# Cross attention of a perceiver block: the exponential's bias on GpSimd, value pieces begun a quarter sooner, and another order of the turned quarters

## Chip, core and metric

The kernel runs on one core of a Trainium2 chip. The metric is the device time of one execution in microseconds (us). Before the change the median of three runs is 582.21 us (581.89 to 582.91).

## What is computed

A block of three parts on 256 latent rows of width 512: cross attention to 4096 context rows, self attention with low-rank projections and rotary parts, and a gated feed-forward with ternary weights and a Hadamard transform. The change lies in the cross attention, which in short is:

```python
q = layernorm(x) @ Wq + bq                      # 16 heads of 32
k, v = (ctx @ Wkv + bkv)                        # 4096 rows each
q, k = fq_sym(q * scale, -1), fq_sym(k, -1)     # per row, 127 steps
v = fq_sym(v, axis=2)                           # per column of a head, over all 4096 rows
p = softmax(q @ k.T); p = fq_unsigned(p, -1)    # 255 steps of the row's maximum
x = x + (p @ v) @ Wp + bp
```

## The kernel before

The code is written engine by engine: TensorE (PE), VectorE (DVE), ScalarE (ACT), GpSimd (POOL) and the DMA queue of SyncE (SP) each have a list of instructions in a fixed order, and semaphores join them. An engine works off its list in order, so an instruction that waits holds back all behind it.

**Units and slots.** A unit is one head with one half (128) of the latent rows: 32 units. The 16 heads lie in four groups of four heads; a group has eight units. The cross attention runs in 34 slots `s`; in slot `s` the scores of unit `s` are made, the exponential of unit `s-1` is taken, and the probabilities of unit `s-2` meet the values. Work of three units is thus open at a time.

**A unit's path.** TensorE makes the scores in four passes of 1024 context rows (`scores`, L616), alternating between two pairs of PSUM banks, 0-1 and 2-3. VectorE multiplies each pass by the key scales of the head, which a DMA brings into a ring of five buffers, and takes the maximum of it (`scale_scores`, L1107, a custom instruction of L1122). After the fourth pass it takes the maximum of the four maxima (`score_max`, L1128) and makes of it the bias of the exponential (`exp_bias`, L1132: one multiply-add on one element per partition). ScalarE takes the exponential of all 4096 scores and rounds to 16 bits (`exponentials`, L1526). TensorE turns the result in four quarters of 1024, eight 128x128 transposes each (`turn_p`, L635); a quarter lands in PSUM bank 4 or 5 and is copied to SBUF by VectorE (quarter 2) or ScalarE (0, 1 and 3) (`store_pT`, L1138 and L1533). Then TensorE multiplies it with the values (`values`, L646).

**Banks 4 and 5.** All turned quarters, of probabilities and of values, use these two banks in turn, in the order in which `turns` (L390) lists them. Before a quarter is turned, `free(bank)` waits until the copy of the quarter before last is done.

**Values of the next group.** While a group's heads are worked, TensorE projects the values of the next one, one piece of 512 context rows per slot, into bank 7: `project_values` (L594) in four quarters of three matmuls (k = 0 to 3), placed between the other steps of the slot. ScalarE stores the piece, unscaled and with its bias, in `v32` (`store_projected_values`, L1517); VectorE takes its absolute maximum (`max_values`, L1088). Slots 1 to 24 have a piece; the first group's pieces are made before and in slot 0.

**Turning slots.** The first two slots of a group (s = 1 and 2, 9 and 10, 17 and 18, 25 and 26) are its `half` 0 and 1 (`values_turned_in`, L384). In half 0 VectorE takes the last piece's maximum and makes the group's scale (`scale_values`, L1094); GpSimd rounds the group's values in four parts of 1024 (L1450); TensorE turns them (`turn_values`, L606), quarters 0 and 1 in half 0, 2 and 3 in half 1; VectorE copies quarters 0 and 2, ScalarE 1 and 3 (`store_values`, L1100 and L1539). The first values product of the new group waits for quarters 0 and 1, the third for 2 and 3.

In TensorE's list the last third of a slot stands as (L774 to L794):

```python
project(piece, [2]); values(s-2, 2)
if half == 0 and group: turn_values(group, 0)
turn_p(s-1, 0)
project(piece, [3]); values(s-2, 3)
if half == 0: turn_values(group, 1 if group else 0)
turn_p(s-1, 1)
if s == 1: turn_values(group, 1)
```

In VectorE's list a half-0 slot stands as: pass 0, maximum of the last piece, scale chain, pass 1, quarter 2 of `turn_p`, pass 2, copy of value quarter 0, pass 3, `score_max`, `exp_bias`.

GpSimd's list in the cross attention is the four groups' roundings, then the scaling of the projection weights `wp_sb` (L1456) and the bias on the residual (L1458). The key scales of later heads stand in SP's queue (L443 to L464) behind a wait for the last piece and the loads of `xr`, `wp` and `bp`.

Of the kernel before, what the change touches and what calls it, by code (L numbers as in the profile page):

```python
# [13 lines left out]
ALU = mybir.AluOpType  # L14
# [6 lines left out]
QT = N // P  # L21
M = 4096
KC = D // P
H, HD = 16, 32
G = 4
# [4 lines left out]
UNITS = H * QT  # L30
SCW = 1024
NCH = M // SCW
# [15 lines left out]
def build(nc, x, ctxT, wk, wv, bk, bvT, wq, bq, wp, bp, wdq, wuq, wqr, wdkv, wuk, wkr, wuv, wo,  # L48
          wg, wu, wd, ident, identb, cosT, sinT, had, out):
    with ExitStack() as es:  # L50
# [339 lines left out]
        def turns(s):  # L390

            g, half = values_turned_in(s)
            out = [("p", s - 2, 2)]
            if half == 1:
                out.append(("v", g, 2))
            out.append(("p", s - 2, 3))
            out += [("v", g, 3)] if half == 1 else [("v", g, 0)] if half == 0 and g else []
            out.append(("p", s - 1, 0))
            if half == 0:
                out.append(("v", g, 1 if g else 0))  # L400
            out.append(("p", s - 1, 1))
            if half == 0 and not g:
                out.append(("v", g, 1))
            return [o for o in out if o[0] == "v" or 0 <= o[1] < UNITS]
# [108 lines left out]
        def _(pe):  # L513
# [92 lines left out]
            def turn_values(g, c):  # L606
                bank = turn_bank["v", g, c]
                free(bank)
                pe.wait_ge(vint, NCH * g + c + 1)
                for b in range(8):  # L610
                    last = pe.transpose(ps[:, bank, :].bitcast(BF16)[:, b * P:(b + 1) * P],
                                        v_low[:, c * SCW + b * P:c * SCW + (b + 1) * P], idb[:, :])
                last.then_inc(vtr, 1)
                read[bank] = (vsa if c % 2 else vsd, 2 * g + c // 2 + 1)
# [114 lines left out]
            for s in range(UNITS + 2):  # L729
# [5 lines left out]
                inline = steps if s else []  # L735
                if now:
                    scores(s, 0)
                    scores(s, 1)
# [4 lines left out]
                for g, j, bank in inline:  # L743
                    project_values(g, j, bank, [0])
# [14 lines left out]
                for g, j, bank in inline:  # L759
                    project_values(g, j, bank, [1])  # L760
# [12 lines left out]
                for g, j, bank in inline:  # L773
                    project_values(g, j, bank, [2])  # L774
# [4 lines left out]
                if half == 0 and group:  # L779
                    turn_values(group, 0)  # L780
                if prev:
                    turn_p(s - 1, 0)
                for g, j, bank in inline:
                    project_values(g, j, bank, [3])
# [4 lines left out]
                if half == 0:  # L789
                    turn_values(group, 1 if group else 0)  # L790
                if prev:
                    turn_p(s - 1, 1)
                if s == 1:
                    turn_values(group, 1)  # L794
                if s == FIRST_OUT + 4:
                    project_first(1, [1])
# [174 lines left out]
        def _(dve):  # L971
# [156 lines left out]
            def score_max(u):  # L1128
                dve.wait_ge(scu, (u + 1) * NCH)
                dve.tensor_reduce(mfin[:, u % 2:u % 2 + 1], smax[:, u % 2, :], AX, ALU.max).then_inc(mf, 1)  # L1130

            def exp_bias(u):  # L1132
                i = (u % QT) * H + u // QT
                dve.wait_ge(mf, u + 1)
                dve.tensor_scalar(ebias[:, u % 2:u % 2 + 1], mfin[:, u % 2:u % 2 + 1], nsq[:, i:i + 1], LN255,  # L1135
                                  ALU.mult, ALU.add).then_inc(eb, 1)
# [64 lines left out]
            for s in range(SLOT_END):  # L1201
# [9 lines left out]
                if now:  # L1211
                    scale_scores(s, 0)
                if half == 0 and s > 1:
                    for g, j, _ in last:
                        max_values(g, j)
                    scale_values(group)
                if s == FIRST_OUT + 4:
                    add_first(0)
                if now:
                    scale_scores(s, 1)  # L1220
# [10 lines left out]
                if half == 0:  # L1231
                    store_values(group, 0)
# [9 lines left out]
                if now:  # L1242
                    exp_bias(s)
# [192 lines left out]
        def _(pool):  # L1436
# [9 lines left out]
            for g in range(G):  # L1446
                pool.wait_ge(vscale, g + 1)
                for c in range(NCH):
                    part = slice(c * SCW, (c + 1) * SCW)
                    pool.tensor_scalar(v32[:, part], v32[:, part], vinv[:, g:g + 1], MAGIC, ALU.mult,  # L1450
                                       ALU.add).then_inc(vint, 1)

            pool.wait_ge(ld_wp, 32)
            pool.wait_ge(ld_xr, 16)
            for g in range(G):
                pool.tensor_scalar(wp_sb[:, g, :], wp_sb[:, g, :], sv[:, g:g + 1], 0.0, ALU.mult, ALU.add).then_inc(wpp, 1)  # L1456
            for t in range(QT):
                pool.tensor_tensor(xr[:, t, :], xr[:, t, :], bp_sb, ALU.add).then_inc(xrb, 1)  # L1458

        @block.scalar  # L1460
        def _(act):
# [119 lines left out]
            for s in range(UNITS + 2):  # L1581
# [15 lines left out]
                if half == 1:  # L1597
                    store_values(group, 3)
                if prev:
                    store_pT(s - 1, 0)  # L1600
                if s:
                    for g, j, bank in steps:
                        store_projected_values(g, j, bank)
                if half == 0 and group:
                    store_values(group, 1)
                if prev:
                    store_pT(s - 1, 1)
                if s == 1:
                    store_values(group, 1)
# [163 lines left out]
```

## Time and profile before

| | us |
|---|---|
| median of three runs | 582.21 |
| lowest, highest run | 581.89, 582.91 |
| span of the profiled execution | 582.8 |
| TensorE busy | 531.9 (91%) |
| VectorE busy | 457.6 (79%) |
| ScalarE busy | 364.7 (63%) |
| GpSimd busy | 28.4 (5%) |

The files give no time of the profiled execution other than its span. Shares of busy time are means over stages with different limits: the cross attention with its 34 slots lies from about 130 to 371 us of the span. In lists in order of time a row has its start, its length, engine, line, operation, shapes and the number of instructions merged in it; a bracket gives the idle time before it and who ended that. A matmul's length contains the way through the array, so the next row starts before it ends, and the pace is read from start to start.

### The profile page before, as it was taken

Reading aid. Unit: us, or ns where it says so; the run is one execution under the profiler, and the core shown is the slowest. Engines: PE = TensorE matmul, PEld = TensorE weight load, DVE = VectorE, ACT = ScalarE, POOL = GpSimd, SP = SyncE. Lnnn points to the kernel's source line nnn. Section 1 sums busy time; section 2 is a strip of 40 time slices with the busy share of each in tenths; the row PEclk is TensorE's granted clock in tenths of the full one; section 3 lists DMA queues with packets and bytes.
Section 4 is the critical chain, followed back from the end, with each engine's and each line's share of the span. In section 5 each row is a group of like instructions: output and inputs, shape, how many; then the busy total and the mean of one; then the engine's idle time right before and its main releaser. Section 6 shows DMA issues by size and latency. Waiting matters only on the chain. (4 is left out here: it accounts for less than half of the span.)

```text
span 582.8 us, 10649 instructions
## 1 busy us (share of the span) xinstructions
PE 531.9 (91%) x4283; PEld 333.8 (57%) x4286; DVE 457.6 (79%) x858; ACT 364.7 (63%) x431; POOL 28.4 (5%) x28
## 2 busy tenths in 40 slices
PE   3999999999899999999998788699999899996995
PEld 2444555543566656665665565488884565652582
DVE  2599999966899989998999797401593889878995
ACT  5624656464799889988998788400343753586342
POOL 0300000000300200030005100000000000000000
PEclk9999999999999999999998788899999999997999
DMA  8723300042345435553556459603938204300000
GB/s 319 264 74 87 130 1 1 0 142 85 119 148 182 165 107 176 166 168 112 160 177 241 170 165 432 265 1 95 319 163 341 106 0 180 111 0 0 2 2 36
DMA packets 20145, 78.84 MB, mean 135 GB/s; under 512 B 2176, under 2 KB 3200, under 8 KB 16896
## 3 DMA queue, kind: packets, MB, share of 16 engines
q1 hardware_dynamic: 20096, 78.16, 37.8%
q8 instruction: 34, 0.56, 0.4%
q14 instruction: 15, 0.12, 0.1%
HBM read 75.27 MB, written 0.79 MB: 131 GB/s over the span
## 5 line engine op out<-in xcount | busy, mean ns | idle before, releaser
L1122 DVE CUSTOM_DVE_ANT_0 arena<-ps,arena 128x1024 f32<-128x1024 f32 x128 | 152.5, 1220 | 16.2 <-issue 7.7
L1530 ACT ACTIVATE arena<-arena,small 128x4096 int16<-128x4096 f32 x32 | 121.5, 3798 | 2.5 <-DVE small L1135 2.4
L600 PE MATMUL ps<-arena 128*128 128x512 f16 x384 | 100.1, 380 | 0.0
L641 PE MATMUL ps<-small,arena 128*128 128x128 bf16 x1024 | 81.7, 225 | 8.1 <-DVE arena L1142 4.8
L566 PE MATMUL ps<-arena 128*128 128x512 f16 x384 | 85.2, 379 | 1.2 <-DVE arena L1053 1.2
L641 PEld LDWEIGHTS ps<-small,arena 128*128 128x128 bf16 x1024 | 61.1, 100 | 17.8 <-issue 6.9
L1537 ACT ACTIVATE arena<-ps 128x512 int32<-128x512 int32 x96 | 56.9, 593 | 21.7 <-PE ps L641 21.3
L815 PE MATMUL ps<-arena 128*128 128x256 f32 (+1 forms) x288 | 67.3, 397 | 0.7 <-ACT arena L1619 0.7
L815 PEld LDWEIGHTS ps<-arena 128*128 128x128 f32 x288 | 55.7, 194 | 11.8 <-issue 3.3
L566 PEld LDWEIGHTS ps<-arena 128*128 128x128 f16 x384 | 37.2, 98 | 43.6 <-issue 1.5
L657 PEld LDWEIGHTS ps<-arena 128*128 128x128 f16 x1024 | 43.0, 97 | 30.1 <-issue 8.2
L600 PEld LDWEIGHTS ps<-arena 128*128 128x128 f16 x384 | 31.2, 98 | 33.1 <-issue 11.8
L630 PE MATMUL ps<-arena 32*128 32x512 bf16 x256 | 39.9, 400 | 7.7 <-DVE small L1122 6.9
L657 PE MATMUL ps<-arena 128*128 128x32 f16 x1024 | 45.7, 177 | 1.1 <-issue 0.6
L1502 ACT ACTIVATE arena<-arena,small 128x2048 f16<-128x2048 f32 x10 | 19.9, 2002 | 42.2 <-DVE small L1036 37.1
L1275 DVE COPY arena<-ps 128x512 f32<-128x512 f32 x13 | 9.0, 692 | 36.8 <-PE ps L815 36.4
L1630 ACT ACTIVATE arena<-ps 128x512 f32<-128x512 f32 x13 | 7.8, 597 | 45.1 <-PE ps L815 45.1
L1523 ACT ACTIVATE arena<-ps,small 128x512 f32<-128x512 f32 x32 | 24.6, 776 | 10.2 <-PE ps L600 7.3
L1450 POOL TENSOR_SCALAR arena<-arena,small 128x1024 f32<-128x1024 f32 x16 | 17.7, 1126 | 270.1 <-DVE small L1098 270.1
L874 PE MATMUL ps<-arena 128*128 128x512 f32 x64 | 30.1, 595 | 0.0
L1044 DVE SCALAR_TENSOR_TENSOR arena<-arena,small 128x2048 f16<-128x2048 f32 x10 | 23.7, 2375 | 7.2 <-ACT arena L1502 7.2
L1091 DVE TENSOR_REDUCE small<-arena 128x1 f32<-128x512 f32 x32 | 21.5, 677 | 4.8 <-ACT arena L1523 4.8
(172 smaller groups left out, 729.5 us busy)
## 6 DMA issues: line engine op xcount, KB each, us to landing
arena<-key_scales SPq DMA_DIRECT2D x64, 512.0 KB, 5.0
arena<-in_ctxT SPq DMA_DIRECT2D x8, 1024.0 KB, 6.8
arena<-in_wg SPq DMA_DIRECT2D x4, 1024.0 KB, 7.2
arena<-in_wo SPq DMA_DIRECT2D x2, 2048.0 KB, 11.6
arena<-in_wu SPq DMA_DIRECT2D x4, 1024.0 KB, 6.9
arena<-in_wd SPq DMA_DIRECT2D x4, 1024.0 KB, 5.8
arena<-in_wuq SPq DMA_DIRECT2D x1, 3072.0 KB, 24.9
arena<-in_wkr SPq DMA_DIRECT2D x1, 2048.0 KB, 13.9
```

Of the source, the lines that this page charges most:

```text
L566: last = pe.matmul(ps[:, c, :], ctx16[cpart][:, k, tok], wk16[wpart][:, k, :], start=(k == 0 and i == 0), stop=(k == KC - 1 and i == 2))
L600: last = pe.matmul(ps[:, bank, :], wv16[wpart][:, k, g * P:(g + 1) * P], ctx16[cpart][:, k, tok], start=(k == 0 and i == 0), stop=(k == KC ...
L630: last = pe.matmul(ps[:, 2 * (n % 2) + a, :], qT4[row, h, t * P:(t + 1) * P], kT[row, h, 4 * r:4 * r + 4, :].rearrange("p a b -> p (a b)") ...
L641: last = pe.transpose(ps[:, bank, :].bitcast(BF16)[:, b * P:(b + 1) * P], p16[u % 2][:, (8 * q + b) * P:(8 * q + b + 1) * P].bitcast(BF16) ...
L657: last = pe.matmul(ps[:, 6, 0:HD], pT[:, b, :], vI[:, tile, r:r + HD], start=(b == 0), stop=(b == 31))
L815: last = pe.matmul(ps[:, n % 6, b * width:(b + 1) * width], lhs(k), rhs(k), start=(k == 0), stop=(k == kc - 1))
L874: pe.matmul(ps[:, 6 + t, :], oT2[:, h, t * P:(t + 1) * P], wo_sb[:, h, :], start=(h == 0), stop=(h == NH - 1)).then_inc(wo2, 1)
L1044: dve.scalar_tensor_tensor(low, src, xscale[:, e:e + 1], high, ALU.mult, ALU.subtract).then_inc(xlo, 1)
L1122: dve.tensor_tensor_reduce(sc[:, u % 2, i * SCW:(i + 1) * SCW], ps[:, 2 * (n % 2):2 * (n % 2) + 2, :].rearrange("p a b -> p (a b)"), skb[: ...
L1523: act.activation(v32[:, j * TOK:(j + 1) * TOK], ps[:, bank, :], ACT.Identity, scale=unscale_v[:, j:j + 1], bias=bv_sb[:, g:g + 1]).then_in ...
L1530: act.activation(p16[u % 2], sc[:, u % 2, :], ACT.Exp, bias=ebias[:, u % 2:u % 2 + 1], scale=sq[:, i:i + 1], accum_out=rsum[:, u:u + 1]).t ...
L1537: act.activation(pT_quarter(q), ps[:, turn_bank["p", u, q], :].bitcast(I32), ACT.Copy).then_inc(tact, 1)
```

## The change

The bias is made by GpSimd, which now goes through the units: in a half-0 slot three roundings, the bias, the fourth rounding. VectorE's `score_max` gets a wait for the bias of two units earlier. In TensorE's list the first quarter of a slot's piece (k = 0) is placed at the end of the slot before. In half 0 turned value quarter 0 stands behind `turn_p(s-1, 0)` and the fourth values product, and quarter 1 behind `turn_p(s-1, 1)`. ScalarE copies value quarters 0 and 3, VectorE 1 and 2; ScalarE stores the piece ahead of `store_pT(s-1, 0)` except in half 0. VectorE's maximum and scale chain in half 0 move behind the second score pass, and its copy of value quarter 1 stands behind the first pass of half 1. On GpSimd the scaling of the projection weights moves behind the bias of unit 27, the two additions behind those of units 28 and 29.

```diff
@@ turns
-            out += [("v", g, 3)] if half == 1 else [("v", g, 0)] if half == 0 and g else []
+            if half == 1:
+                out.append(("v", g, 3))
             out.append(("p", s - 1, 0))
             if half == 0:
-                out.append(("v", g, 1 if g else 0))
+                out.append(("v", g, 0))
             out.append(("p", s - 1, 1))
-            if half == 0 and not g:
+            if half == 0:
                 out.append(("v", g, 1))
@@ turn_values
-                read[bank] = (vsa if c % 2 else vsd, 2 * g + c // 2 + 1)
+                read[bank] = (vsa if c in (0, 3) else vsd, 2 * g + c // 2 + 1)
@@ tensor, slot loop
+                following = value_steps(s + 1)
...
-                    project_values(g, j, bank, [0])
+                    project_values(g, j, bank, [1])
...
-                    project_values(g, j, bank, [1])
+                    project_values(g, j, bank, [2])
...
-                    project_values(g, j, bank, [2])
+                    project_values(g, j, bank, [3])
                 if late:
                     values(s - 2, 2)
-                if half == 0 and group:
-                    turn_values(group, 0)
                 if prev:
                     turn_p(s - 1, 0)
-                for g, j, bank in inline:
-                    project_values(g, j, bank, [3])
                 if late:
                     values(s - 2, 3)
                 if half == 0:
-                    turn_values(group, 1 if group else 0)
+                    turn_values(group, 0)
                 if prev:
                     turn_p(s - 1, 1)
-                if s == 1:
+                if half == 0:
                     turn_values(group, 1)
+                for g, j, bank in following:
+                    project_values(g, j, bank, [0])
@@ vector
             def score_max(u):
                 dve.wait_ge(scu, (u + 1) * NCH)
+                if u >= 2:
+                    dve.wait_ge(eb, u - 1)
-            def exp_bias(u):
...
                 if now:
                     scale_scores(s, 0)
+                if half == 1:
+                    store_values(group, 1)
+                if s == FIRST_OUT + 4:
+                    add_first(0)
+                if now:
+                    scale_scores(s, 1)
                 if half == 0 and s > 1:
                     for g, j, _ in last:
                         max_values(g, j)
                     scale_values(group)
-                if s == FIRST_OUT + 4:
-                    add_first(0)
-                if now:
-                    scale_scores(s, 1)
...
                     scale_scores(s, 2)
-                if half == 0:
-                    store_values(group, 0)
...
-                if now:
-                    exp_bias(s)
@@ gpsimd
+            for u in range(UNITS):
+                group, half = values_turned_in(u)
+                if half == 0:
+                    for c in range(NCH - 1):
+                        round_values(group, c)
+                exp_bias(u)
+                if half == 0:
+                    round_values(group, NCH - 1)
+                if u == FIRST_OUT:
+                    pool.wait_ge(ld_wp, 32)
+                    for g in range(G):
+                        pool.tensor_scalar(wp_sb[:, g, :], wp_sb[:, g, :], sv[:, g:g + 1], 0.0, ALU.mult,
+                                           ALU.add).then_inc(wpp, 1)
+                elif u in (FIRST_OUT + 1, FIRST_OUT + 2):
+                    t = u - FIRST_OUT - 1
+                    pool.wait_ge(ld_xr, 16)
+                    pool.tensor_tensor(xr[:, t, :], xr[:, t, :], bp_sb, ALU.add).then_inc(xrb, 1)
@@ scalar, slot loop
+                early = steps if s and half != 0 else []
+                for g, j, bank in early:
+                    store_projected_values(g, j, bank)
                 if prev:
                     store_pT(s - 1, 0)
-                if s:
+                if half == 0:
                     for g, j, bank in steps:
                         store_projected_values(g, j, bank)
-                if half == 0 and group:
-                    store_values(group, 1)
+                    store_values(group, 0)
                 if prev:
                     store_pT(s - 1, 1)
-                if s == 1:
-                    store_values(group, 1)
```

`exp_bias` and `round_values` on GpSimd are the former instructions of VectorE and GpSimd with their waits; the bias also waits for the exponential of two units earlier.

## Rows read from the trace of the kernel before

**Rows 1.** List in order of time, TensorE, an ordinary slot; bracket: idle before.

```profile
227.84 0.39 PE L630 MATMUL ps<-arena 32*128 32x512 bf16 x4
228.16 0.62 PE L641 MATMUL ps<-small,arena 128*128 128x128 bf16 x8
228.62 0.81 PE L600 MATMUL ps<-arena 128*128 128x512 f16 x3
229.27 0.35 PE L657 MATMUL ps<-arena 128*128 128x32 f16 x8
229.47 0.61 PE L641 MATMUL ps<-small,arena 128*128 128x128 bf16 x8
230.01 0.39 PE L630 MATMUL ps<-arena 32*128 32x512 bf16 x2
```

**Rows 2.** List in order of time, ScalarE, the same slot.

```profile
228.45 3.80 ACT L1530 ACTIVATE arena<-arena,small 128x4096 int16<-128x4096 f32 x1
...
233.10 0.60 ACT L1537 ACTIVATE arena<-ps 128x512 int32<-128x512 int32 x1 [0.28 <-PE ps L641]
...
234.91 3.80 ACT L1530 ACTIVATE arena<-arena,small 128x4096 int16<-128x4096 f32 x1
```

**Rows 3.** List in order of time, VectorE, the same slot: maximum and bias.

```profile
233.66 0.16 DVE L1130 TENSOR_REDUCE small<-small 128x1 f32<-128x4 f32 x1
...
234.33 0.20 DVE L1135 TENSOR_SCALAR small<-small 128x1 f32<-128x1 f32 x1
```

**Rows 4.** List in order of time, TensorE, the second group's turning slots.

```profile
197.72 0.39 PE L630 MATMUL ps<-arena 32*128 32x512 bf16 x4
...
201.91 0.39 PE L630 MATMUL ps<-arena 32*128 32x512 bf16 x2 [0.68 <-DVE small L1122]
...
209.39 0.62 PE L641 MATMUL ps<-small,arena 128*128 128x128 bf16 x8 [0.89 <-DVE arena L1142]
...
214.92 0.39 PE L630 MATMUL ps<-arena 32*128 32x512 bf16 x4
```

**Rows 5.** List in order of time, TensorE, first and last scores of the third group's pair.

```profile
253.66 0.39 PE L630 MATMUL ps<-arena 32*128 32x512 bf16 x4
...
271.32 0.39 PE L630 MATMUL ps<-arena 32*128 32x512 bf16 x4
```

**Rows 6.** List in order of time, GpSimd: roundings of 1024, projection weights of 512.

```profile
200.76 4.43 POOL L1450 TENSOR_SCALAR arena<-arena,small 128x1024 f32<-128x1024 f32 x4 [50.05 <-DVE small L1098]
...
317.48 2.71 POOL L1456 TENSOR_SCALAR arena<-arena,small 128x512 f32<-128x512 f32 x4
```

**Rows 7.** List in order of time, VectorE, the second group's half-0 slot.

```profile
198.25 1.22 DVE L1122 CUSTOM_DVE_ANT_0 arena<-ps,arena 128x1024 f32<-128x1024 f32 x1
...
199.40 0.68 DVE L1091 TENSOR_REDUCE small<-arena 128x1 f32<-128x512 f32 x1
...
200.50 0.17 DVE L1098 RECIPROCAL small<-small 128x1 f32<-128x1 f32 x1
200.62 1.23 DVE L1122 CUSTOM_DVE_ANT_0 arena<-ps,arena 128x1024 f32<-128x1024 f32 x1
...
201.77 0.69 DVE L1142 COPY arena<-ps 128x512 int32<-128x512 int32 x1
```

**Rows 8.** List in order of time, ScalarE, the same slot: stores of quarter, piece, values.

```profile
204.18 0.60 ACT L1537 ACTIVATE arena<-ps 128x512 int32<-128x512 int32 x1 [1.47 <-PE ps L641]
204.83 0.78 ACT L1523 ACTIVATE arena<-ps,small 128x512 f32<-128x512 f32 x1
205.51 1.01 ACT L1543 ACTIVATE arena<-ps 128x1024 f16<-128x1024 int16 x1
```

**Rows 9.** List in order of time, VectorE, first pass of the fourth group's half-1 slot.

```profile
319.15 1.22 DVE L1122 CUSTOM_DVE_ANT_0 arena<-ps,arena 128x1024 f32<-128x1024 f32 x1 [0.88 <-DMA arena<-key_scales]
```

**Rows 10.** Windows: second and fourth pair; busy us by engine, PEclk: granted clock.

```profile
198.00:216.00 18.00, 15.98 (x214) 10.54 (x211) 15.62 (x35) 15.00 (x16) 4.43 (x4) 1.00 0.34 117
310.00:330.00 20.00, 15.34 (x207) 11.42 (x204) 16.00 (x38) 15.01 (x15) 9.57 (x10) 0.74 0.59 224
```

More of the change, by code:

```diff
@@ L1129, in score_max @@
                 dve.wait_ge(scu, (u + 1) * NCH)
+                if u >= 2:
+                    dve.wait_ge(eb, u - 1)
                 dve.tensor_reduce(mfin[:, u % 2:u % 2 + 1], smax[:, u % 2, :], AX, ALU.max).then_inc(mf, 1)
-            def exp_bias(u):
[L1133 to L1136, printed above, removed]
             def store_pT(u, q):
@@ L1444, in _, with exp_bias, round_values @@
             bias_queries()
-            for g in range(G):
-                pool.wait_ge(vscale, g + 1)
[L1448 to L1458, printed above, removed]
+            def exp_bias(u):
+                i = (u % QT) * H + u // QT
+                pool.wait_ge(mf, u + 1)
+                if u >= 2:
+                    pool.wait_ge(ex, u - 1)
+                pool.tensor_scalar(ebias[:, u % 2:u % 2 + 1], mfin[:, u % 2:u % 2 + 1], nsq[:, i:i + 1], LN255,
+                                   ALU.mult, ALU.add).then_inc(eb, 1)
+            def round_values(g, c):
+                pool.wait_ge(vscale, g + 1)
+                part = slice(c * SCW, (c + 1) * SCW)
+                pool.tensor_scalar(v32[:, part], v32[:, part], vinv[:, g:g + 1], MAGIC, ALU.mult,
+                                   ALU.add).then_inc(vint, 1)
+            for u in range(UNITS):
[15 more added lines that the diff above has]
+                    pool.tensor_tensor(xr[:, t, :], xr[:, t, :], bp_sb, ALU.add).then_inc(xrb, 1)
         @block.scalar
```

## Prediction

> **What bounds the kernel now.** I read the busy shares by window first, then TensorE's list in order of time, then the other engines beside it. The share of busy time is no guide here: in the ordinary slots of the cross attention TensorE, ScalarE and VectorE are all nearly full, and only the order in time says which one paces.
>
> *Ordinary slots* (one piece of values, no turned values). TensorE goes from step to step with no idle time in its list. Its steps, start to start [rows 1]: scores .32, a turned quarter .46, a quarter of a value piece .65, a values product .20, and .54 for a turned quarter with scores behind it, so a change to scores costs about .10. ScalarE waits only 0.28 a slot, for a turned quarter, and its exponentials are 6.46 us apart [rows 2]. So TensorE sets 6.46 a slot. VectorE's bias (0.20) ends 0.71 after the maximum ended [rows 3], and 0.38 before the exponential that uses it starts (234.53 against 234.91, [rows 2, 3]): nobody waits for it.
>
> *Turning slots* (two per group of heads; the pair of the second group starts at 197.72 and ends at 214.92). TensorE's own work is two slots and four turned value quarters, which are the same eight transposes as a turned quarter, some .45 each: 2 x 6.46 + 1.80 = 14.7. The pair takes 17.20, so some 2.5 is waiting: 0.68 for a score pass of VectorE and 0.89 for its copy of a quarter are the largest idle rows [rows 4]. The third group's pair takes 17.66 [rows 5].
>
> **The change part by part.** One profiled execution gives all durations; its span is 582.8, 0.6 above the median of the runs (582.21), and the files give no other time for it. I sum against the span and take off 0.6.
>
> *Bias to GpSimd.* The trace has no GpSimd instruction of one element. Four roundings of 1,024 take 4.43 and four of 512 take 2.71 [rows 6]: 1.11 and 0.68 each, 0.43 per 512, hence 0.25 at no elements. Bounds: nothing and 0.68. I take 0.25, what the two rows give at the size in question. GpSimd starts 0.09 after VectorE's reciprocal ends (200.67 to 200.76 [rows 6, 7]); I allow 0.17 for the way to ScalarE, twice that. The bias is then ready 0.51 after the maximum instead of 0.71. It saves 0.20 of VectorE's time in a slot that TensorE paces, so nothing. If it took 0.68, ScalarE's store of the piece would come late for the next piece's first quarter, which now stands at the slot's end. From an exponential over the quarter's store, the piece's store, that first quarter and the next scores to VectorE's maximum (four passes 4.60, a copy 0.60, the maximum 0.28) and the bias of the next-but-one exponential is 3.78 + .65 + .84 + .75 + .53 + 5.48 + .26 + .68 = 12.97, 6.49 a slot: 18 ordinary slots lose 0.03 each. Bounds 0 and +0.6; I take 0. The added waits are on work of two units earlier (VectorE's maximum on that bias, GpSimd's bias on that exponential), done a slot before: 0.
>
> GpSimd and VectorE might also hold each other up. The trace shows GpSimd rounding from 200.76 on while VectorE's score pass of 200.62 takes 1.23 [rows 6, 7], the time of its neighbour at 198.25. The Trainium skill (SBUF — State Buffer, section "SBUF: two separate sides") says that a GpSimd instruction and a VectorE one that uses both SBUF read ports exclude each other for their whole length. By that rule, were the piece's maximum (0.68) such an instruction, the bias would wait for it, the same path would take 6.62 a slot, and 18 slots would lose some 3 us. The trace gives no sign of that, and I put in 0.
>
> *Piece begun a quarter sooner.* The quarter (.65) moves from after the next slot's first scores to before them. TensorE's sum per slot is the same. But VectorE's first score pass starts 0.53 after TensorE's first scores (198.25 against 197.72 [rows 4, 7]), so VectorE now starts each slot about 0.65 later against TensorE's work. In ordinary slots that slack is free. ScalarE now stores the piece ahead of the first turned quarter; it had 0.28 to spare [rows 2]: 0. The first slot grows by .65 and the last piece's slot gives it back: 0.
>
> *Half-0 turning slot, walked from its first scores (T = 0).* TensorE alone reaches the third values product at .32 + .44 + .65 + .20 + .54 + .32 + .65 + .29 + .32 + .65 = 4.38. VectorE: pass at .53, second at 1.68, done 2.83; piece maximum and scale chain 1.22 (199.40 to 200.62), then the quarter's copy 0.69 and 0.06 to TensorE: 4.80 [rows 7]. TensorE waits 0.42. The old 0.68 before the last scores is gone, since the chain has moved behind the second pass. GpSimd's first rounding runs from about 4.2 to 5.3, in time; the bias stands behind three of them, ready at 7.8, and ScalarE comes to its exponential at 8.3. Then: turned quarter at 5.00, values 5.44, turned value quarter 0 at 5.64, next turned quarter 6.08. That one needs the bank that ScalarE empties: turned by 5.61, stored 0.60 later: 6.30, a wait of 0.22. **The step that decides** is turned value quarter 1, ready at 6.74. With two quarters turned alternately into two banks, and the two value quarters now second and fourth of the four that stand last, it uses the bank of value quarter 0, which ScalarE (not VectorE as before) must copy, and ScalarE does so after a store of the quarter and the store of the piece: 5.64 + .65 + .68 + 1.01 [rows 8] + .06 = 8.05. TensorE waits 1.31. Behind it in TensorE's queue stand the next piece's first quarter and the next slot's scores, and VectorE and GpSimd sit idle for those. The quarter ends the slot at 8.05 + .44 + .75 = 9.24.
>
> *Half-1 slot (T = 0 again).* VectorE: pass .53 to 1.68, its new copy of value quarter 1 to 2.36; the first values product of the new head needs it at 1.41 and waits 1.0. Second pass to 3.43, copy of the quarter to 4.11; the last quarter of the old unit needs the bank of it, free at 4.17, but TensorE is there at 3.05: 1.1 wait. Before it was 0.89 [rows 4]; the added copy stands in the queue ahead of it. Value quarter 3's store by ScalarE ends 7.53, 0.2 late for the third values product. The slot ends near 9.6.
>
> The pair: 9.24 + 9.6 = 18.8 against 17.20: **+1.6** in the second group; against 17.66 [rows 5] **+1.2** in the third. The first group has the same order, so I take +1.6. In the fourth group there are no pieces left. There VectorE waits 0.88 for key scales [rows 9], queued behind loads that wait for the last piece; that piece now ends about .65 sooner, so up to 0.88 goes, while the extra copy and the bank stay. Bounds -0.9 and +1.6; I take 0. The five slots after it lose VectorE's 0.20 of bias: from -1.0 to 0; ScalarE's exponential and stores stand next in line, so 0. Projection weights and residual move later on GpSimd, to slots 27 to 29: 2.71 [rows 6] and two additions, first needed two slots later, hidden by those slots; without that cover 2.71 and the additions. No DMA is moved.
>
> Sum: 1.6 + 1.6 + 1.2 + 0 = **+4.4**. 582.8 + 4.4 - 0.6 = **586.6**. The stage after the cross attention needs its result, so it passes the delay on.
>
> **The rivals.**
> *TensorE's clock falls too.* In the second group's pair the granted clock is 1.00, in the fourth's 0.74 [rows 10], after TensorE had waited for the score pass behind the scale chain, and again behind the key scales; the levels are 2.4 and 1.2 GHz, so 0.52 of 20 us was at the lower one. My walk puts gaps of 1.31, 1.0 and 1.1 close together, against 0.68 and 0.89 [rows 4] in the pair that kept its clock. If each of three pairs got what the fourth has, 10.4 us at half clock, the most it could cost is 5.2 each; with TensorE waiting much of it anyway I take 2, so +2 to +6: 588.6 to 592.6. The Trainium skill (TensorE: Matmul & The Clock Gate, "A second HAM failure mode: psum-queue depth-cycling") says that short idles between groups, from cycling through PSUM banks, make the clock swing between its two levels; by that rule this rival holds. The trace bears it out only in the fourth pair.
>
> *Faster: TensorE is not held at value quarter 1.* If ScalarE's copy of value quarter 0 came by about 6.7 in place of 8.05 (its store of the piece or of the quarter sooner than I have it), the pair keeps the gain of the moved chain. Price: the 0.68 wait in three pairs and the 0.88 of the fourth, -2.9, so 579.3. For it: VectorE sheds 0.69 of copy and 0.20 of bias in the half-0 slot. Against it: three stores in a row on ScalarE [rows 8] and one bank.
>
> *It does nothing.* TensorE paces the ordinary slots, so bias and piece buy nothing, and gains of the fourth group (-0.9 to -1.9 with the bias) cancel losses half as large as mine: about 582.2.
>
> **How the numbers follow.** Full clock as walked 0.46; clock falls 0.26; nothing 0.10; faster 0.18. Slower is 0.72. About 0.2% is what a measurement of this kernel can tell from no change. The likeliest case is 586.6; its own range, by its bounds, is 584.5 to 589. Down to 581.5 the range takes in the case of nothing and leaves out most of the faster one; up to 592.5 it takes in the clock. About 0.2 is left out.
>
> **What would show it.** In the profile after: ordinary slots still 6.46; bias rows on GpSimd near 0.25; in each half-0 slot an idle row of TensorE of about 1.3 before the second group of turned values, released by ScalarE's copy of value quarter 0; in each half-1 slot about 1.0 before a values product and 1.1 before a turned quarter, both released by VectorE; pairs of 18.8. I am wrong if the pairs fall under 17.2, if ordinary slots change, or if the bias is the releaser of an exponential.

## The result and the profile after

The kernel after takes **590.19 us** (median of 4 runs, 589.69 to 591.8). The kernel before took 582.05 us beside it (median of 4, 580.91 to 582.91): ratio 1.0139, 95% interval 1.0119 to 1.0159. The change makes the kernel 8.1 us slower. The forecast was 586.6 us, slower, in a range of 581.5 to 592.5: the sign and the range hold, the loss is nearly twice the 4.4 us of the sum.

The second group's pair of turning slots, from the scores at 199.79 to those at 218.74, in TensorE's list in order of time (start, length, then after the operation the idle time before it and what ended it):

```profile
199.79 0.40 PE L631 MATMUL ps<-arena 32*128 32x512 bf16 x4
...
204.53 0.36 PE L658 MATMUL ps<-arena 128*128 128x32 f16 x8 [0.16 <-DVE arena L1138]
...
207.84 0.62 PE L612 MATMUL ps<-small,arena 128*128 128x128 bf16 x8 [1.18 <-ACT arena L1556]
208.30 0.81 PE L601 MATMUL ps<-arena 128*128 128x512 f16 x3
209.05 0.40 PE L631 MATMUL ps<-arena 32*128 32x512 bf16 x4
...
211.51 0.35 PE L658 MATMUL ps<-arena 128*128 128x32 f16 x8 [0.87 <-issue]
...
213.21 0.62 PE L642 MATMUL ps<-small,arena 128*128 128x128 bf16 x8 [0.89 <-DVE arena L1138]
...
218.74 0.40 PE L631 MATMUL ps<-arena 32*128 32x512 bf16 x4
```

The pair is 18.95 us where it was 17.20 [rows 4]. The 0.68 before the last scores of half 0 is gone; in its place stands 1.18 before value quarter 1 (L612), ended by ScalarE's copy of value quarter 0 (L1556). The row "0.87 <-issue" is a wait too: it ends 0.1 after VectorE's copy of value quarter 1, the CAST below. ScalarE's list in order of time, of the half-0 slot, which [rows 8] showed of before:

```profile
205.39 0.60 ACT L1550 ACTIVATE arena<-ps 128x512 int32<-128x512 int32 x1 [1.28 <-PE ps L642]
206.10 0.78 ACT L1536 ACTIVATE arena<-ps,small 128x512 f32<-128x512 f32 x1
206.78 1.01 ACT L1556 ACTIVATE arena<-ps 128x1024 f16<-128x1024 int16 x1
```

VectorE's list of the half-1 slot:

```profile
209.57 1.23 DVE L1122 CUSTOM_DVE_ANT_0 arena<-ps,arena 128x1024 f32<-128x1024 f32 x1 [2.45 <-PE ps L631]
...
210.72 0.69 DVE L1104 CAST arena<-ps 128x1024 f16<-128x1024 int16 x1
211.32 1.22 DVE L1122 CUSTOM_DVE_ANT_0 arena<-ps,arena 128x1024 f32<-128x1024 f32 x1
...
212.46 0.69 DVE L1138 COPY arena<-ps 128x512 int32<-128x512 int32 x1
```

Store of a quarter, store of the piece, copy of the values: three in a row on ScalarE, and TensorE stands for the third while VectorE idles 2.45 for TensorE's next scores. In half 1 TensorE stands for the CAST (0.87), then for the COPY behind the second pass (0.89).

The fourth group, by windows of its half-0 slot, the first part of its half-1 slot and the rest of that (length, busy us of each engine, granted clock, DMA share, GB/s). The kernel after:

```profile
315.13:322.92 7.79, 4.92 (x84) 3.50 (x82) 7.07 (x18) 6.48 (x7) 3.58 (x4) 1.00 0.89 275
322.92:327.40 4.48, 1.54 (x30) 1.17 (x28) 2.53 (x4) 3.89 (x2) 1.12 (x1) 1.00 1.00 397
327.40:335.25 7.85, 6.34 (x69) 4.23 (x67) 4.59 (x11) 2.72 (x5) 0.27 (x1) 0.57 0.17 67
```

The same stretches of the kernel before:

```profile
310.67:319.06 8.39, 6.26 (x89) 4.73 (x86) 7.43 (x17) 6.38 (x8) 5.97 (x7) 0.80 0.91 336
319.06:323.50 4.44, 2.53 (x37) 1.73 (x37) 3.58 (x6) 4.41 (x4) 3.60 (x4) 0.88 0.92 372
323.50:328.65 5.15, 4.53 (x55) 3.22 (x56) 3.16 (x8) 2.20 (x5) 0.00 (x0) 0.50 0.02 4
```

Half 0 is 0.60 shorter; half 1 is 12.33 instead of 9.59. Its first pass is the row that answers to [rows 9], in VectorE's list, and the wait in it has grown from 0.88 to 2.49. The pass starts 1.95 behind the exponential with which half 1 begins, where it was 0.09; from the pass to the end of half 1 it is 10.38, where it was 9.50, and the last stretch has a low clock in both kernels (0.57 and 0.50):

```profile
324.87 1.23 DVE L1122 CUSTOM_DVE_ANT_0 arena<-ps,arena 128x1024 f32<-128x1024 f32 x1 [2.49 <-DMA arena<-key_scales]
```

TensorE stands for the copy behind that pass, as in the second group, but for longer:

```profile
326.81 0.35 PE L658 MATMUL ps<-arena 128*128 128x32 f16 x8 [2.94 <-issue]
```

The bias on GpSimd, on the page among the costliest groups (count, busy us, mean ns, idle before). In ordinary slots the exponentials stay 6.46 apart (225.15 and 231.61, then 238.06; compare [rows 2]):

```profile
L1445 POOL TENSOR_SCALAR small<-small 128x1 f32<-128x1 f32 x32 | 8.6, 268 | 284.1 <-DVE small L1132 283.7
```

Two rows of GpSimd's list in order of time:

```profile
203.96 3.32 POOL L1451 TENSOR_SCALAR arena<-arena,small 128x1024 f32<-128x1024 f32 x3 [4.29 <-DVE small L1098]
...
217.53 0.27 POOL L1445 TENSOR_SCALAR small<-small 128x1 f32<-128x1 f32 x1 [8.68 <-DVE small L1132]
```

### The profile page after: what moved, and what is told of

Read it like the earlier page. It is cut to its first block, busy times and chain, and to the rows that moved or that the text cites. A ratio compares the mean times of both kernels' runs of the same rounds, so it can differ in the third digit from the quotient of the medians.

```text
span 588.4 us, 10711 instructions
## 1 busy us (share of the span) xinstructions
PE 530.9 (90%) x4286; PEld 329.7 (56%) x4286; DVE 453.2 (77%) x826; ACT 365.9 (62%) x431; POOL 37.1 (6%) x60
## 4 chain that ended last, share of the span: by engine, by line
PE 30%; DVE 10%; issue 9%; POOL 2%; ACT 2%; POOLq 0%; ACTq 0%; DVEq 0%
PE ps L815 11%; PE ps L874 3%; PE ps L601 3%; PE ps L642 2%; PE ps L832 2%; PE ps L856 2%; PE ps L836 1%; DVE arena L311 1%; DVE arena L310 1%; PE ps L631 1%; PE ps L658 1%; PE ps L933 1%; ACT arena L1662 1%; DVE small L1314 1%; PE ps L847 1%
## 5 line engine op out<-in xcount | busy, mean ns | idle before, releaser
L567 PEld LDWEIGHTS ps<-arena 128*128 128x128 f16 x384 | 37.2, 98 | 43.6 <-issue 1.5
L658 PEld LDWEIGHTS ps<-arena 128*128 128x128 f16 x1024 | 41.5, 97 | 32.7 <-issue 14.4
L601 PEld LDWEIGHTS ps<-arena 128*128 128x128 f16 x384 | 31.3, 98 | 33.3 <-issue 11.8
L1445 POOL TENSOR_SCALAR small<-small 128x1 f32<-128x1 f32 x32 | 8.6, 268 | 284.1 <-DVE small L1132 283.7
```

The source lines that it names most:

```text
L567: last = pe.matmul(ps[:, c, :], ctx16[cpart][:, k, tok], wk16[wpart][:, k, :], start=(k == 0 and i == 0), stop=(k == KC - 1 and i == 2))
L601: last = pe.matmul(ps[:, bank, :], wv16[wpart][:, k, g * P:(g + 1) * P], ctx16[cpart][:, k, tok], start=(k == 0 and i == 0), stop=(k == KC ...
L658: last = pe.matmul(ps[:, 6, 0:HD], pT[:, b, :], vI[:, tile, r:r + HD], start=(b == 0), stop=(b == 31))
```

## Experiments

Twelve kernels, in three sets: e1 to e4, e5 to e8, e9 to e12. The kernel before was run beside each set (582.66, 582.99 and 582.67 us), and each ratio is to the kernel before of its set. One table serves all: from the starts of the exponentials in ScalarE's list of each profiled execution, the length of each group's pair (exponentials 0 to 2, 8 to 10, 16 to 18, 24 to 26) and of the stretch from exponential 26 to 31; then the median and its ratio to before. The lengths are of one execution each; the medians are of 4 to 12.

| kernel | 1st | 2nd | 3rd | 4th | 26-31 | median us | ratio, interval |
|---|---|---|---|---|---|---|---|
| before | 20.37 | 17.19 | 17.51 | 17.98 | 32.81 | 582.05 | |
| after | 23.23 | 18.95 | 18.96 | 20.12 | 31.73 | 590.19 | 1.0139 (1.0119-1.0159) |
| e1 bias alone | 21.13 | 17.22 | 17.28 | 17.17 | 32.55 | 582.19 | 0.9988 (0.9974-1.0003) |
| e2 early quarter alone | 20.63 | 17.31 | 17.31 | 18.64 | 30.64 | 584.1 | 1.003 (1.001-1.0051) |
| e3 order alone | 21.66 | 18.96 | 18.97 | 17.87 | 30.32 | 589.33 | 1.0101 (1.0072-1.013) |
| e4 after, copies swapped | 21.58 | 17.30 | 17.30 | 18.88 | 30.24 | 582.75 | 1.0002 (0.9986-1.0019) |
| e5 after, values before piece | 22.72 | 19.93 | 18.33 | 18.95 | 30.94 | 588.59 | 1.0094 (1.0072-1.0117) |
| e6 early but last piece | 20.63 | 17.30 | 17.29 | 18.16 | 32.19 | 584.92 | 1.0026 (1.0004-1.0048) |
| e7 bias, quarter first | 20.38 | 16.60 | 16.59 | 16.87 | 31.18 | 578.7 | 0.9925 (0.9908-0.9942) |
| e8 order, swap, bias, quarter first | 20.38 | 16.75 | 16.74 | 17.12 | 31.39 | 579.26 | 0.9933 (0.9913-0.9952) |
| e9 after, quarter first | 23.23 | 17.90 | 17.87 | 18.00 | 31.26 | 585.6 | 1.0051 (1.0035-1.0066) |
| e10 after, swap, quarter first | 20.45 | 16.18 | 16.18 | 17.11 | 32.44 | 579.09 | 0.994 (0.992-0.996) |
| e11 quarter first alone | 19.34 | 16.71 | 16.60 | 16.99 | 31.33 | 579.9 | 0.9949 (0.9933-0.9964) |
| e12 after, last piece in own slot | 24.50 | 20.23 | 18.96 | 18.31 | 30.66 | 592.09 | 1.0154 (1.0134-1.0174) |

Theory A: the order of the turned values, with the copy of value quarter 0 on ScalarE, carries the loss. Theory B: the bias on GpSimd does. Theory C: the early quarter does, and the later start of VectorE in each slot.

**The three parts alone.** e1 is before with the bias on GpSimd, among its roundings, and with the later scaling of the projection weights (the diffs here are cut to the lines that matter, "..." marks a gap):

```diff
-                if now:
-                    exp_bias(s)
...
+                exp_bias(u)
```

> The kernel before with the bias alone on GpSimd (with the roundings and the later projection weights interleaved as in the change). Theory A, the order of turned values carries the loss: TensorE paces the ordinary slots, so within 1 us of before; bias rows on GpSimd 0.27 us, ordinary slots 6.46 us, the second group's pair 17.2 us. Theory B, the bias behind three roundings or the way over GpSimd costs: +3 us or more, with exponentials released by GpSimd in ordinary slots.

e2 is before with the early quarter and ScalarE's earlier store of the piece:

```diff
+                for g, j, bank in following:
+                    project_values(g, j, bank, [0])
```

> The kernel before with only the value piece begun a quarter sooner and ScalarE's earlier store of the piece. Theory A: ordinary slots 6.46 us, the pairs 17.2 to 17.6 us, the whole 0 to +1.5 us. Theory C, the later start of VectorE against TensorE carries the loss: pairs near 18 us, the whole +3 us or more.

e3 is before with the new order of turned values, the copies that go with it, and the scale chain behind VectorE's second pass:

```diff
-                read[bank] = (vsa if c % 2 else vsd, 2 * g + c // 2 + 1)
+                read[bank] = (vsa if c in (0, 3) else vsd, 2 * g + c // 2 + 1)
...
-                if half == 0 and group:
-                    turn_values(group, 0)
```

> The kernel before with only the order of turned quarters and values, the copies of values dealt as in the change, and VectorE's moved scale chain; bias on VectorE, piece at its old place. Theory A: pairs 18.7 us or more with TensorE waiting 1.2 to 1.5 us for ScalarE's copy of value quarter 0 in each half-0 slot, and the whole +5 to +8 us, as the full change. Theory C: pairs under 17.8 us, the whole under +2 us.

The order alone costs 1.01%, the early quarter 0.3%, the bias nothing that can be told from no change. B falls, A holds, C is a small part. e3 shows, without early quarter or new bias, the three waits of the kernel after and pairs of 18.96 and 18.97. Its profiled execution took 585.37 us, the shortest of its six, so the rows show the waits and not the whole 1.01%. In TensorE's list:

```profile
206.42 0.62 PE L612 MATMUL ps<-small,arena 128*128 128x128 bf16 x8 [1.40 <-ACT arena L1542]
...
209.44 0.35 PE L658 MATMUL ps<-arena 128*128 128x32 f16 x8 [0.87 <-issue]
...
211.14 0.62 PE L642 MATMUL ps<-small,arena 128*128 128x128 bf16 x8 [0.81 <-DVE arena L1141]
```

**The copies swapped (e4).** The kernel after, but in half 0 VectorE copies value quarter 0, behind its third pass, and ScalarE copies quarter 1, behind its last turned quarter:

```diff
-                read[bank] = (vsa if c in (0, 3) else vsd, 2 * g + c // 2 + 1)
+                read[bank] = (vsa if c % 2 else vsd, 2 * g + c // 2 + 1)
```

> The full change with one thing put back: VectorE copies value quarter 0 in half 0 (behind the third score pass) and ScalarE quarter 1, behind its last turned quarter. Theory A: the wait for value quarter 0 falls from 1.2 to about 0.3 us, the wait of the new head's first product in half 1 vanishes, pairs 16.6 us, the whole 2 to 4 us under before (578 to 581). Theory B or C: the bias and the early quarter stay, so it stays 3 us or more over before.

The kernel is back at 582.75 us: the whole loss of the change hangs on which engine makes two copies, and where in its list. The wait of 1.18 is gone, and so is the CAST that stood in VectorE's list in half 1. The gain over before that was hoped for did not come: pairs of 17.30, not 16.6. What is late next stands in half 1, VectorE's copy of a turned quarter behind two score passes that now start later (TensorE's list):

```profile
209.29 0.62 PE L642 MATMUL ps<-small,arena 128*128 128x128 bf16 x8 [1.32 <-DVE arena L1138]
```

**Values ahead of the piece (e5).** The kernel after, with two of ScalarE's three stores in half 0 exchanged:

```diff
+                    store_values(group, 0)
                     for g, j, bank in steps:
                         store_projected_values(g, j, bank)
-                    store_values(group, 0)
```

> The kernel after, but in the half-0 slots ScalarE copies value quarter 0 ahead of storing the piece. If the copy of value quarter 0 carries the loss, TensorE's wait at value quarter 1 falls from 1.18 us by one piece store, about 0.65 us, to some 0.5 us, and part of that comes back where the next piece's first quarter waits for the piece store; the three pairs become 0.4 to 0.5 us shorter each and the whole 588 to 589.5 us, 1 to 2 us below the kernel after. If the loss lies with the early quarter or the bias, the wait may shrink but the pair keeps its 18.95 us and the whole its 590.2 us.

As A had it: the wait at value quarter 1 falls from 1.18 to 0.45, the first and third pairs are 0.51 and 0.63 shorter, the median 1.6 us lower. But the second pair is 0.98 longer, and the windows say why (columns as above):

```profile
209.00:212.00 3.00, 1.31 (x19) 0.67 (x17) 3.00 (x7) 2.36 (x2) 0.00 (x0) 1.00 0.46 182
212.00:215.00 3.00, 2.93 (x19) 1.48 (x20) 1.84 (x4) 0.60 (x1) 0.00 (x0) 0.52 0.00 0
```

TensorE was busy 1.31 of 3 us, with the waits of 0.87 and 0.89 around, and then the granted clock fell to 0.52. Against its third group's half-1 slot, which has the same waits and a clock of 1.00, this one is 1.49 longer (11.57 against 10.08). So the rival of the falling clock does occur, here in one pair of the execution.

**The early quarter (e6).** e2, but the last piece begins in its own slot as before:

```diff
-                following = value_steps(s + 1)
+                following = value_steps(s + 1) if s != SLOTS * (G - 1) - 1 else []
```

> The kernel before with the early quarter and the earlier piece store, for every piece but the last, which begins in its own slot as before. If the early quarter costs through the last piece's earlier end and with it the start of the last transfers, the issue of wp takes 0.47 us again, the key scales land about 9.7 us behind the last piece instead of 11.8 us, and the whole is 582.7 to 583.5 us. If it costs in the turning slots themselves, the whole stays at about 584 us.

The fourth pair shrinks from 18.64 to 18.16, but the whole is 584.92, no better than e2. The early quarter's 0.3% is thus not in the last piece's end; nor is it in the second and third pairs (17.3, as without it). Part of it stands in the ordinary slots. ScalarE's exponentials in e2, of the second group's half 1 and of the two slots behind it:

```profile
216.12 3.79 ACT L1531 ACTIVATE arena<-arena,small 128x4096 int16<-128x4096 f32 x1
...
222.91 3.80 ACT L1531 ACTIVATE arena<-arena,small 128x4096 int16<-128x4096 f32 x1 [0.22 <-DVE small L1136]
...
229.36 3.80 ACT L1531 ACTIVATE arena<-arena,small 128x4096 int16<-128x4096 f32 x1 [0.22 <-DVE small L1136]
```

VectorE's bias (L1136), which stands in its list behind the maximum of the piece, now ends last: all 18 exponentials of e2's ordinary slots wait 0.22 to 0.23 for it, and 17 of e6's wait at least 0.22. The first ordinary slot of each group is 6.78 or 6.79 long where it was 6.46, 1.0 us in the three groups; the others stay 6.46. In the kernel after, where GpSimd makes the bias, no ordinary exponential waits for it and that first slot is 6.45 or 6.46. So the bias on GpSimd, worth nothing alone, does away with a wait that the early quarter makes. What that is worth in the median was not measured (no kernel has these two parts alone), and the rest of the 0.3% is not placed.

**The turned quarter first (e7, e11, e9).** VectorE copies the turned quarter ahead of its second score pass in half 1. e7 is this with the bias on GpSimd, e11 this alone on the kernel before, e9 this on the kernel after:

```diff
+                if late and half == 1:
+                    store_pT(s - 2, 2)
                 if now:
                     scale_scores(s, 1)
...
-                if late:
+                if late and half != 1:
                     store_pT(s - 2, 2)
```

> The kernel before with the bias on GpSimd, and in the half-1 slots VectorE copies the turned quarter ahead of the second score pass's maxima. If the pair is set by TensorE's waits for copies, the half-1 wait of about 0.9 us for VectorE's copy of a turned quarter goes, each of the three pairs is some 0.9 us shorter than with the bias alone (16.3 us for 17.2 us) and the whole 579 to 580 us. If the maxima set it, the later second pass gives it all back: pairs of 17.2 us and 582 us.

> The kernel before with VectorE's copy of the turned quarter ahead of the second score pass in half 1, and the bias left on VectorE. If the bias is hidden in either order, pairs are 16.6 us and the whole 578.5 to 579.5 us, as with the bias on GpSimd. If the bias comes to count once the turned quarter no longer waits, pairs are 16.9 to 17.2 us and the whole 580 to 581.5 us.

> The kernel after, but in the half-1 slots VectorE copies the turned quarter ahead of the second score pass. If each wait of TensorE for a copy lengthens the pair by itself, the half-1 wait of 0.89 us for a turned quarter goes or shrinks, the three pairs of 18.95 us become 18.1 to 18.4 us, and the whole 587.5 to 588.5 us. If the half-0 wait for ScalarE's copy of value quarter 0 sets the pair alone, nothing changes and the whole stays at 590 us.

The 0.89 wait of before [rows 4] goes in e7, and the idle row that TensorE's list has there is smaller:

```profile
210.59 0.35 PE L657 MATMUL ps<-arena 128*128 128x32 f16 x8 [0.55 <-issue]
```

Its second and third pairs are 0.62 and 0.69 shorter than e1's (0.9 was expected), and e7 is **578.7 us**, 0.75% faster than before: the best median of the study, though its interval overlaps with those of e8, e10 and e11. Without the bias (e11) the second and third pairs are the same within 0.11 and the median is 1.2 us higher, with intervals that overlap: the bias stays hidden in the slots, and any gain of it is at the edge of what can be measured. On the kernel after (e9) the second and third pairs lose 1.05 and 1.09, the fourth 2.12, and the whole 4.6 us, more than the 1.7 to 2.7 expected: the copy of value quarter 0 does not set the pair alone, the waits add up. Its first pair did not shrink; the granted clock of 139 to 162 us was 0.93 there, 1.00 in the kernel after.

**Both waits mended, with and without the early quarter (e8, e10).** e8 has order, swap, bias and quarter first on the kernel before, e10 swap and quarter first on the kernel after, so that they differ in the early quarter:

```diff
+                for g, j, bank in following:
+                    project_values(g, j, bank, [0])
```

> Bias on GpSimd, the change's order of turned quarters ahead of turned values, but no early quarter; VectorE copies value quarter 0 in half 0 and ScalarE quarter 1, and in half 1 VectorE copies the turned quarter ahead of the second score pass. If the two copies behind which TensorE waited (value quarter 0 on ScalarE, the turned quarter on VectorE) carry the pair, pairs are 15.6 to 16.2 us and the whole 576.5 to 579 us. If the last transfers or the pieces' eviction set it, pairs stay at about 17.3 us and the whole at 582 us.

> The kernel after with the two copies swapped (VectorE value quarter 0, ScalarE quarter 1) and the turned quarter ahead of the second score pass in half 1: the whole change with both of its waits mended. If the early quarter costs by itself, as it did added to the kernel before (+0.3%), the whole is 580.5 to 581.5 us, over 1 us above the same kernel without it. If its cost hung on the waits, the pairs are 15.6 to 16.6 us and the whole 578 to 579.5 us.

e8 is faster than before (0.9933), though its pairs stop at 16.75, not at 15.6 to 16.2, and the whole just misses its range. In e10 the early quarter makes the second and third pairs 0.57 and 0.56 shorter still, 16.18, with one idle row in TensorE's list of the half-1 slot:

```profile
206.85 0.62 PE L642 MATMUL ps<-small,arena 128*128 128x128 bf16 x8 [0.18 <-DVE arena L1138]
```

So the early quarter does not cost by itself: it makes those pairs shorter where TensorE no longer stands for these copies and GpSimd makes the bias, as in both of these kernels. The whole, 579.09, does not show it against e8's 579.26; the stretch from exponential 26 to 31 is 1.05 longer in e10. Against the kernel after, the same change with these copies moved is 11 us lower.

**The last piece in its own slot (e12).** The kernel after with e6's edit.

> The kernel after, but the last piece begins in its own slot. If the last piece's earlier end puts the last transfers where they wait longer, VectorE's wait for the key scales in the fourth group falls from 2.49 us to some 0.9 us, the fourth group's pair from 20.1 to 18.5 us, and the whole to 588.5 to 589.3 us. If the order of values sets that pair too, it stays near 20 us and the whole at 590 us.

The fourth pair did as the first theory says: no wait for key scales in it, 18.31 for 20.12. The whole did not: 592.09 us. The profiled execution lost 1.27 and 1.28 in the first two pairs (24.50 and 20.23, against 23.23 and 18.95 in the kernel after), at a lower clock by its windows:

```profile
137.00:162.00 25.00, 19.87 (x179) 10.44 (x178) 15.01 (x32) 15.77 (x16) 4.97 (x6) 0.93 0.24 86
200.00:220.00 20.00, 16.85 (x200) 10.10 (x200) 14.77 (x33) 14.12 (x15) 4.99 (x7) 0.91 0.35 106
```

In the kernel after the windows 139:162 and 200:220 read 1.00. A further 3.1 us came after exponential 31 (224.55 us to the end of the span against 221.42), in stretches where the clock was again lower (0.92 against 0.99 in the last 21 us). So the DMA wait of the kernel after goes when the last piece begins in its own slot, but no gain of the whole is shown for that.

## Why the prediction was right in sign and too small

**The bias** takes 0.268 us (0.25 was worked out) and is worth nothing on the kernel before, as e1 measured; beside the early quarter it does away with the wait that e2 and e6 have. For GpSimd and VectorE holding each other up, the score pass that I had named is a weak witness: it reads one of its inputs from PSUM (`arena<-ps,arena`), so it cannot stand for an instruction that reads twice from SBUF. What the trace shows is that no instruction was drawn out: the score pass at 204.39 takes 1.22 amid the roundings that GpSimd runs from 203.96 on, the piece's maximum at 224.64 takes its 0.68 beside the bias at 224.82 (0.27), and ordinary slots stay 6.46, not 6.62. On the section "SBUF: two separate sides" of the Trainium skill (SBUF — State Buffer): what its rule would have cost, were that maximum such an instruction, does not show in this kernel. One sign that I had named as mine to fail did appear, off the ordinary slots: the bias releases two of the 32 exponentials, the first (idle 1.48, where before it waited 2.42 for VectorE's bias) and one near the end (0.45).

**The turning slots** came out as walked. Half 0: 9.26 for 9.24; half 1: 9.69 for 9.6; the wait for ScalarE's copy of value quarter 0, the step that decides, 1.18 for 1.31; in half 1 0.87 and 0.89 for 1.0 and 1.1. By the exponentials the pairs grew by 1.76 and 1.45 in the second and third group (forecast 1.6 and 1.2), and the first group ends 1.40 later (forecast 1.6), its pair being 2.86 longer but beginning 1.46 sooner. e3 and e4 show the mechanism from both sides: the order alone brings the loss, two copies exchanged take it away.

**The step that failed is the fourth group, "I take 0".** It had the wait for key scales going, because the last piece ends 0.65 sooner. That wait grew to 2.49, the pair by 2.14, past the upper bound of 1.6: half 0 gave 0.60, the later first pass of half 1 took 1.86, and the rest of half 1, with the extra copy, 0.88. The premise held: SP issued the load that follows the last piece 1.79 ahead of the exponential with which half 0 begins, where before it was 1.16 ahead. What I left out is that the loads behind the last piece need not land sooner when it ends sooner: after SP issued the load that follows the last piece, the pass could start 11.5 us later (313.34 to 324.87), against 9.6 before (309.51 to 319.15). The issue of the projection weights on that queue, in SP's list in order of time, took longer. In the kernel after:

```profile
313.76 1.23 SPq L464 DMA_DIRECT2D arena<-in_wp  x1
```

In the kernel before:

```profile
309.93 0.47 SPq L463 DMA_DIRECT2D arena<-in_wp  x1
```

e12, without the early last piece, has no such wait in the slot (issue 0.89). But e9 and e10, with the early last piece, have none either. Nor does the issue decide it: e3 waits 1.07 with an issue of 0.47, e5 waits nothing with one of 1.06. What sets the landing is open.

**The sum.** Between the two profiled executions the last exponential is 5.52 later: -1.46 at the first, +2.86, +1.76, +1.45 and +2.14 in the pairs, -1.08 after them, -0.15 elsewhere; the spans differ by 5.6. The forecast was 4.4. That these two lie so near is partly luck: of the 2.14 that the fourth group was not to have, 1.08 came back behind it, where I had counted nothing. The medians differ by 8.1, and the other 2.5 lies in the base: I took before's profiled execution as 0.6 above the median. In the kernel after the time was 1.83 above the span (590.23 and 588.4) and in e1 1.77 (581.77 and 580.0), so before's span of 582.8 stands for about 584.6, some 2.4 above the median of 582.21. Its fourth pair (17.98 with a DMA wait, where e1 had 17.17 with none) and its first exponential (139.23, the latest of all fourteen traces; e3 and e6, with the bias on VectorE too, 137.93 and 137.95) suggest that part of its length is not in every execution. So a wait of the trace that I set against losses need not be in a typical run.

**The rivals.** *The clock falls too:* not in the first three pairs of the profiled execution, where the granted clock was 1.00 in spite of idle rows of 1.18, 0.87 and 0.89 in the second; its windows:

```profile
139.00:162.00 23.00, 17.60 (x178) 9.47 (x177) 14.72 (x30) 15.04 (x16) 4.98 (x6) 1.00 0.30 93
200.00:220.00 20.00, 16.77 (x215) 10.28 (x212) 15.37 (x32) 15.46 (x15) 4.98 (x6) 1.00 0.32 106
257.00:277.00 20.00, 16.77 (x211) 9.98 (x210) 15.35 (x35) 15.46 (x16) 5.24 (x7) 1.00 0.31 107
```

But e5, e9 and e12 have windows of 0.91 to 0.93 in pairs with the same or smaller waits, at 1.3 to 1.5 a pair where it can be read. I kept it as all or nothing; it comes pair by pair, and none of these rows tells a pair that falls from one that does not. e3 points the same way: its profiled execution (585.37 us, mean clock 0.982) is 3 to 5 us below its other five (588.44 to 590.43, clocks 0.970 to 0.977). For the kernel after, the loss needs no such fall: its profiled execution took 590.23 us, the median, with the highest mean clock of its four (0.979; the others 0.968 to 0.976). How much of the other executions' time is clock was not measured. The rule of the Trainium skill (TensorE: Matmul & The Clock Gate, "A second HAM failure mode: psum-queue depth-cycling") fits the pairs that fell and not the equal ones beside them. *Faster:* fell; ScalarE's copy came as late as walked. *Nothing:* fell; only with the copies swapped do gains and losses cancel.

**The early quarter** was taken at 0, with "in ordinary slots that slack is free". Alone that fails, at 0.3% (e2, e6): VectorE's bias was 0.38 ahead of the exponential [rows 2, 3], less than the 0.65 by which VectorE starts later. In the kernel after the 0 holds in the ordinary slots, but because GpSimd makes the bias there; I had priced the two parts apart and did not see that one needs the other.

## What to carry to other kernels

When turned tiles share two banks, reordering the turns also changes which engine's copy each turn waits for; write down, for each turn, the copy it needs and what stands before that copy in its engine's list, and give the copy to the engine that is free at that moment. The gain here lay in one copy of that kind: the copy that TensorE waits for ahead of the score pass that nobody waits for yet, 0.5% alone and 0.75% with the bias moved. Price the parts of a change together as well as apart: a slack of 0.38 that one part uses up can be what another part gives back. And put a profiled execution's span against the run times before summing: a wait that stands in one trace may not be in the median.

## What was not expected of the hardware

The granted clock answers differently to equal waits: the same pair of turning slots ran at 1.00 in the kernel after and at 0.91 in e12 (18.95 and 20.23 us). The loads behind the last piece could be used 9.6 us after it in one kernel and 11.5 in another, with the issue of one load at 0.47 and 1.23 us. GpSimd's one-element instruction takes 0.27, which a line through its roundings of 512 and 1024 elements had given to 0.02.
